# Output weights begun inside the attention, and the last layer's weights and first rows prepared inside the output projection

### What is the reference?

```python
x = x + attn0(layernorm(x)); x = x + ffn0(layernorm(x))
out = softmax(causal(q @ k.T * scale)) @ v           # 32 heads, (4, 512, 32 * 128)
x = x + out.reshape(B, S, H * VD) @ wo.T
h = layernorm(x)
routing = softmax(h[:, 179:-1].mean(1) @ router_W.T + router_b)
base = h @ W.T + b                                   # (1024 -> 1024)
lora = einsum('bser,eor,be->bso', einsum('bsd,erd->bser', h, A), B, routing) * 2
x = x + base + lora
```

### What does the change do?

A new class `OutWeights` holds the projection's weights and turned outputs. Pieces 0 to 2 of `mwd` are loaded in the middle of the attention, piece 3 behind its last unit; their halves are made there, and the first quarter of `OT` for tiles 0 to 2 is turned there. Inside the projection, the last layer's 14 pieces are loaded through three buffers and squared; all squares are summed behind tile 11's products; pieces 0 to 6 are loaded a second time, and the halves of pieces 0 to 3 are made behind tile 12's addition. Rows 0 to 2 are normalized, split and turned there too. The last layer begins with pieces 4 to 13 left to split; its rings for rows are 1, 2 and 3 buffers instead of 3, 3 and 4.

```diff
@@ layers
+            feed.place(right, "N", "right", 0, (3, 3, 4))
...
+        with ExitStack() as late:
+            ow.raw = [late.enter_context(nc.sbuf_tensor(f"rm{i}", [128, 1024], F, side="right")) for i in range(3)]
+            with ExitStack() as outs, ExitStack() as last:
+                ow.place(outs)
+                attention(**g)
+                mid.close()
+                feed.place(last, "N1", "left", 2 * NT, (1, 2, 3))
+                lw.place(lambda name, shape, dt=F: last.enter_context(nc.sbuf_tensor(f"F1_{name}", shape, dt)), 1, a,
+                         [r[:, 0:784] for r in ow.raw])
+                out_projection(**g)
+                outs.close()
+                lora_layer1(**g)
@@ new class OutWeights
+    G = 3
+    EARLY = 4
...
+    def sp_load(self, e, w, kt):
+        w.wait_ge(self.s_ml, kt - 2)
+        e.dma_start(self.raw[kt % 3][:, :].rearrange("p (f n) -> p f n", f=2),
+                    self.mwd[:, :, kt, :].rearrange("f p n -> p f n")).then_inc(self.s_m[kt % 3], 16)
+
+    def act_high(self, e, w, kt):
+        w.wait_ge(self.s_m[kt % 3], 16 * (kt // 3 + 1))
+        e.activation(self.m(0, kt), self.raw[kt % 3][:, :], ACT.Copy, scale=self.ms.col(self.ms.SCALE)).then_inc(self.s_mh, 1)
+
+    def dve_low(self, e, w, kt):
+        w.wait_ge(self.s_mh, kt + 1)
+        e.scalar_tensor_tensor(self.m(1, kt), self.raw[kt % 3][:, :], self.ms.col(self.ms.SCALE), self.m(0, kt),
+                               ALU.mult, ALU.subtract).then_inc(self.s_ml, 1)
+
+    def sp_turn_piece(self, e, j, p):
+
+        e.dma_start_transpose(self.OT[j][:, 2 * p:2 * p + 2, :, :, :].rearrange("p g l k c -> p (g l k) c"),
+                              self.od[j, :, 2 * p:2 * p + 2, :, :].rearrange("p g l c -> p (g l c)")).then_inc(self.s_o[p % 3], 16)
+
+    def sp_turn(self, e, j):
+        e.dma_start_transpose(self.OT[j % 3][:, :, :, :, :].rearrange("p g l k c -> p (g l k) c"),
+                              self.od[j, :, :, :, :].rearrange("p g l c -> p (g l c)")).then_inc(self.s_o[j % 3], 16)
+
+    def pe_turned(self, w, j, kt):
+        p = kt // 4
+        if j < self.G:
+            w.wait_ge(self.s_o[p % 3], 16 * self.G * (p // 3 + 1))
+        else:
+            w.wait_ge(self.s_o[j % 3], 16 * self.G * (1 if j % 3 else 2) + 16 * (j // 3))
@@ Lora (rings of raw weight pieces: 3 for the last layer, 6 before)
+    def sp_load(self, e, w, q):
+        c, k = self.PARTS[q % self.N]
+        p = q - len(self.raw)
+        if 0 <= p < self.again:
+            w.wait_ge(self.s_sq, self.N * self.L + p + 1)
+        elif p >= 0:
+            self.split_done(w, p - self.again)
...
+    def pe_totals(self, e, w, ones, bank):
+
+        w.wait_ge(self.s_sq, self.N * (self.L + 1))
+        for c in range(4):
+            last = min(4 * c + 4, self.N)
+            for n in range(4 * c, last):
+                i = e.matmul(bank[:, c:c + 1], ones[:, :], self.sq[:, n:n + 1], start=n == 4 * c, stop=n == last - 1)
+        i.then_inc(self.s_sum, 1)
@@ attention, loops over u: ScalarE, VectorE, SyncE
+            if NU < u <= NU + 4:
+                ow.act_high(e, w, u - NU - 1)
...
+            if NU < u <= NU + 4:
+                ow.dve_low(e, w, u - NU - 1)
...
+            if u == NU // 2:
+                for kt in range(3):
+                    ow.sp_load(e, w, kt)
+            if u == NU + 2:
+
+                w.wait_ge(s_ot[0], 16 * 15)
+                ow.sp_turn_piece(e, 0, 0)
+                ow.sp_load(e, w, 3)
+                ow.sp_turn_piece(e, 1, 0)
+                ow.sp_turn_piece(e, 2, 0)
@@ out_projection
+    NORMED, TOTALS = 3, 11
...
+            if j == TOTALS:
+                lw.pe_totals(e, w, ones, tot)
...
+        for kt in range(EARLY, 16):
+            ow.act_high(e, w, kt)
+        for n in range(lw.N):
+            lw.act_square(e, w, n)
+            if n in (5, 8, 11):
+                feed.act_high(e, w, N1 + n // 3 - 1)
+        for n in range(4):
+            lw.act_split(e, w, n)
...
+            if NORMED <= j < NORMED + 3:
+                stats(j - NORMED)
+                feed.dve_apply(e, w, N1 + j - NORMED, xb[:, j - NORMED, :])
+            if j == NORMED + 3:
+                stats(3)
+            if j == TOTALS:
+                lw.dve_totals(e, w, tot, s_tot)
+                lw.dve_all_inverses(e, w, 2.0)
+            if j == TOTALS + 1:
+                for n in range(4):
+                    lw.dve_split(e, w, n)
...
+        loads = iter(range(EARLY, 16))
+        ow.sp_load(e, w, next(loads))
         for i in range(2):
             w.wait_ge(s_ot[i], 16 * 16)
-        load_m(0)
-        for p in range(4):
+        for p in range(1, 4):
+            if p == 3:
+                w.wait_ge(ow.s_o[0], 16 * G)
             for j in range(G):
-                e.dma_start_transpose(OT[j][:, 2 * p:2 * p + 2, :, :, :].rearrange("p g l k c -> p (g l k) c"),
-                                      od[j, :, 2 * p:2 * p + 2, :, :].rearrange("p g l c -> p (g l c)")).then_inc(s_o[j], 16)
-                if 4 * p + j + 1 < 16:
-                    load_m(4 * p + j + 1)
-            if p < 3:
-                load_m(4 * p + 4)
+                ow.sp_turn_piece(e, j, p)
+                ow.sp_load(e, w, next(loads))
+        for kt in loads:
+            ow.sp_load(e, w, kt)
...
         for j in range(G, NT):
             w.wait_ge(s_col, j - 2)
-            e.dma_start_transpose(OT[j % 3][:, :, :, :, :].rearrange("p g l k c -> p (g l k) c"),
-                                  od[j, :, :, :, :].rearrange("p g l c -> p (g l c)")).then_inc(s_o[j % 3], 16)
+            ow.sp_turn(e, j)
             if j % 4 == 3 and j + 1 < NT:
                 for t in range(j + 1, j + 5):
                     load_x(t)
+            if j == 4:
+                w.wait_ge(ow.s_ml, 16)
+            if 6 <= j < 9:
+                feed.sp_turn(e, w, N1 + j - 6)
+            if 4 <= j < 9:
+                for n in range(3 * (j - 4), min(3 * (j - 4) + 3, lw.N)):
+                    lw.sp_load(e, w, n)
+            if j in (11, 12):
+                for n in range(2):
+                    lw.sp_load(e, w, lw.N + 2 * (j - 11) + n)
+            if j == 13:
+                for n in range(4, 7):
+                    lw.sp_load(e, w, lw.N + n)
@@ lora_layer1: ScalarE, SyncE (VectorE and GpSimd lose the same steps)
-        for n in range(2):
-            lw.act_square(e, w, n)
-        feed.act_high(e, w, N1 + 0, h0)
-        for n in range(2, 4):
-            lw.act_square(e, w, n)
-        for n in range(4):
-            lw.act_split(e, w, n)
-        feed.act_high(e, w, N1 + 1)
-        for n in range(4, 8):
-            lw.act_square(e, w, n)
         for n in range(4, 8):
             lw.act_split(e, w, n)
-        feed.act_high(e, w, N1 + 2)
+        feed.act_high(e, w, N1 + 3)
         for n in range(8, 12):
-            lw.act_square(e, w, n)
-        for n in range(8, 12):
-            lw.act_split(e, w, n)
-        for n in range(12, 14):
-            lw.act_square(e, w, n)
-        for n in range(12, 14):
             lw.act_split(e, w, n)
         keep(0)
         keep(1)
-        feed.act_high(e, w, N1 + 3)
+        for n in range(12, 14):
+            lw.act_split(e, w, n)
...
-        for n in range(6):
-            lw.sp_load(e, w, n)
-        feed.sp_turn(e, w, N1 + 0)
-        feed.sp_turn(e, w, N1 + 1)
+        lw.sp_load(e, w, lw.N + 7)
         e.dma_start(bias[:, :], a["b1"].partition_broadcast(128)).then_inc(lw.s_bias, 16)
         e.dma_start(mean[:, :], a["cst"][:, C_MEAN:C_N]).then_inc(lw.s_bias, 16)
-        for n in range(6, lw.N):
-            lw.sp_load(e, w, n)
-            if n == 7:
-                feed.sp_turn(e, w, N1 + 2)
+        for n in range(8, lw.N):
+            lw.sp_load(e, w, lw.N + n)
         feed.sp_turn(e, w, N1 + 3)
```

More of the change, by code:

```diff
@@ L121, in __init__, with place @@
         self.s_ft = [sem(f"ft{i}") for i in range(4)]
-    def place(self, ctx, name, side):
+    def place(self, ctx, name, side, first, rings):
         def sb(what, shape, dt=F):
             return ctx.enter_context(self.nc.sbuf_tensor(f"{name}_{what}", shape, dt, side=side))
-        self.hb = [sb(f"h{i}", [128, D]) for i in range(3)]
-        self.hl = [sb(f"hl{i}", [128, 2 * D], H16) for i in range(3)]
-        self.hT = [sb(f"hT{i}", [128, 2 * KD, 128], H16) for i in range(4)]
+        self.first = first
+        self.hb = [sb(f"h{i}", [128, D]) for i in range(rings[0])]
+        self.hl = [sb(f"hl{i}", [128, 2 * D], H16) for i in range(rings[1])]
+        self.hT = [sb(f"hT{i}", [128, 2 * KD, 128], H16) for i in range(rings[2])]
@@ L131, in halves, with at, before, wait_free @@
+    def at(self, ring, n):
+        return ring[(n - self.first) % len(ring)]
+    def before(self, ring, n):
+        m = n - len(ring)
+        return m if m >= self.first else None
     def halves(self, n):
-        t = self.hT[n % 4]
+        t = self.at(self.hT, n)
         return t[:, 0:KD, :], t[:, KD:2 * KD, :]
```

(239 more changed lines are left out.)

36 lines of the change are left out of this document (9 added, 27 removed).

### Where does the old version spend its time?

One profiled execution on the slowest core, in us unless ns is written; L12 is line 12 of the kernel. 1 busy time (PEld: TensorE's weight loads), 2 busy tenths in 40 slices (PEclk: granted clock), 3 DMA queues, 4 the chain that ended last, 5 costly groups with the idle time before them and its releaser, 6 DMA issues. The chain is left out here.

```text
span 1760.7 us, 32183 instructions
## 1 busy us (share of the span) xinstructions
PE 1594.6 (91%) x12482; PEld 980.2 (56%) x12482; DVE 1029.3 (58%) x2772; ACT 877.4 (50%) x1670; POOL 810.9 (46%) x705
## 2 busy tenths in 40 slices
PE   5898489899778999999999999779999999489998
PEld 5566255555444677777777777534444444255554
DVE  5698366776576888888888888641100000344433
ACT  4774431221465999999999999730000000331110
POOL 2222334444563888888888888700000000243440
PEclk8899799999899999999999999889999999689999
DMA  9673534553541999999999999994434220433231
GB/s 328 209 257 117 145 91 96 144 144 96 120 92 32 173 176 197 173 188 185 183 188 171 194 170 186 186 261 143 98 84 96 48 48 1 131 79 84 72 81 75
DMA packets 556568, 244.04 MB, mean 139 GB/s; under 512 B 502016, under 2 KB 532736, under 8 KB 556032
## 3 DMA queue, kind: packets, MB, share of 16 engines
q1 hardware_dynamic: 556416, 241.98, 60.2%
HBM read 67.88 MB, written 48.23 MB: 66 GB/s over the span
## 5 line engine op out<-in xcount | busy, mean ns | idle before, releaser
L1695 POOL TENSOR_TENSOR xb<-xb 128x1280 f16<-128x1280 f32 x128 | 335.7, 2623 | 4.0 <-ACT xb L1587 4.0
L1579 ACT ACTIVATE xb<-D_S,D_sv,qw_c 128x512 f32<-128x512 f32 (+3 forms) x512 | 289.8, 624 | 2.7 <-DVE D_sv L1641 2.6
L48 PE MATMUL F_o<-F_wh,N_hT 128*128 128x384 f16 (+1 forms) x768 | 256.3, 334 | 6.5 <-DVE F_wl L899 6.5
L92 POOL TENSOR_SCALAR mv<-mv 128x1 f32<-128x1 f32 x64 | 26.8, 418 | 507.0 <-DVE mv L87 506.0
L49 PE MATMUL F_o<-F_wl,N_hT 128*128 128x384 f16 (+1 forms) x768 | 256.4, 334 | 0.0
L50 PE MATMUL F_o<-F_wh,N_hT 128*128 128x384 f16 (+1 forms) x768 | 256.0, 333 | 0.0
L1632 DVE TENSOR_REDUCE D_S<-D_S 128x1 f32<-128x512 f32 (+3 forms) x512 | 227.8, 491 | 21.5 <-PE D_S L1538 21.0
L48 PE MATMUL E_o<-E_mh,E_ot 128*128 128x512 f16 x512 | 195.7, 382 | 15.5 <-DVE E_ml L1803 11.4
L859 ACT ACTIVATE F_junk<-F_raw 128x768 f32<-128x768 f32 (+2 forms) x28 | 22.8, 814 | 362.0 <-DMA F_raw<-in_w 360.9
L50 PE MATMUL E_o<-E_mh,E_ot 128*128 128x512 f16 x512 | 195.8, 382 | 0.0
L49 PE MATMUL E_o<-E_ml,E_ot 128*128 128x512 f16 x512 | 195.7, 382 | 0.0
(11 more groups left out here) (212 smaller groups left out, 3599.5 us busy)
## 6 DMA issues: line engine op xcount, KB each, us to landing
A_wo<-in_wo SPq DMA_DIRECT2D x16, 1024.0 KB, 6.0
od<-D_os SPq DMA_DIRECT2D x32, 512.0 KB, 4.5
mwd<-A_mst SPq DMA_DIRECT2D x32, 256.0 KB, 2.5
xd<-xb SPq DMA_DIRECT2D x16, 512.0 KB, 4.0
E_rm<-mwd SPq DMA_DIRECT2D x16, 512.0 KB, 5.0
xb<-xd SPq DMA_DIRECT2D x16, 512.0 KB, 5.8
out_x<-xb SPq DMA_DIRECT2D x16, 512.0 KB, 3.4
xb<-in_x SPq DMA_DIRECT2D x6, 1024.0 KB, 19.2
```

What stands on the lines that cost most here:

```text
L48: e.matmul(out, a[0], b[0], start=start, stop=False, **kw)
L1579: m = e.activation(p[:, AT[i]:AT[i] + N], Sb[n % 4][:, c:c + N], ACT.Exp, scale=qw.col(qw.NEG, g), bias=s[:, 7 - i:8 - i])
L1695: e.tensor_tensor(P2[u % 3][:, 1280:2560], P[u % 3][:, :], P2[u % 3][:, 0:1280], ALU.subtract).then_inc(s_pl, 1)
```

### What were the times without the change?

| | |
|---|---|
| measured, median of 3 | 1768.78 us (1764.72 to 1769.34) |
| profiled execution | 1762.44 us, span 1760.7 us |
| TensorE busy | 1594.6 us, 91% of the span |
| projection's first and last matmul starts | 1155.4 and 1495.2 us |
| VectorE adds one half of a tile's projection (L1810) | 745 ns, twice for a tile |
| VectorE's low halves of four weight pieces (L899) | 3.87 us |
| `mwd` piece, DMA issue to landing | 5.0 us |

### What did the forecast say?

TensorE bounds the kernel while fed and is starved at both block borders; 33 us at the last layer's start plus 5 at the projection's start less 11 at tile 13 saves 27 us, giving 1741 us, range 1730 to 1752.

### What happened to the run time?

Faster: a run takes 1.5% less time than it did.

The changed kernel takes 1741.56 us (median of 4, 1738.84 to 1743.4) against 1768.57 us (median of 4): a ratio of 0.985, 95% interval 0.9829 to 0.9871. The profiled execution's span is 1737.1 us, 23.6 us less than the 1760.7 us of before.

The account below looks back on a forecast made before the run.

Parts of the forecast that it names:

- last layer's start: First four column chunks of tiles 0 and 1 in the last layer: 55.4 us before, about 22 after, saving 33 us.
- border into the projection: At the projection's start, the 11.4 us wait for the first low half goes, but not whole: gain 5 us.
- early loads in the attention: Loads in the attention, together with the smaller rings, should cost a few us at most, since TensorE's order is kept.
- tile 13's turn held by a load: In the projection, piece 3's second load waits for piece 0's split, so tile 13 can't be turned two tiles ahead: 11 us lost.
- the 2 to 4 us for a low clock and the small buffers: At the last layer's start, 2 to 4 us for a lower clock and pieces still coming through three buffers.
- its lower clock: In the projection, beyond TensorE's stand of about 10 us at tile 13, 1 to 2 us more at a lower clock.
- a delay of some 3 us: ScalarE meets piece 3 ahead of its last attention output, delaying the last store and the border by some 3 us.
- a wait of 11.4 us: At the projection's start, the wait for the first low half, 11.4 us, which goes, but not whole.

### Why was the prediction right in its time, and which steps missed?

The kernel got 1.5% faster, 1768.57 to 1741.56 us, because the last layer's squares, sums, scales and first rows now run beside the output projection's products. Before, TensorE waited 27.6 us for squares at the last layer's start, with the clock at 0.76 on average over that stretch; the last layer's first three tiles took 79.7 us from the projection's last addition and now take 38.05. The forecast of 1741 us rested on that mechanism, but its terms missed and cancelled; that it met the time within 1 us is luck:

| step | forecast | the two traces |
|---|---|---|
| last layer's start | -33 us | -41.6 us |
| border into the projection | -5 us | -4.6 us |
| early loads in the attention | none in the sum | +1.5 us |
| attention begins later | none | +3.1 us |
| tile 13's turn held by a load | +11 us | +13.0 us |
| the sums among the projection's products | not seen | +4.8 us |
| the rest of the projection | none | +0.2 us |
| sum | -27 us | -23.6 us |

The medians are 27.0 us apart, as forecast, and the two profiled executions 23.6 us.

**Last layer's start: right mechanism, wrong at both ends.** The forecast set 55.4 us before against 22 us after, for the 96 matmuls of the first two column chunks of tiles 0 and 1. But the 55.4 us, read up to 1551.0 us in the trace before, hold only 81 of the 96; all of them took 58.9 us. After the change they took 17.6 us: 0.164 us a matmul instead of the 0.172 that the forecast took from a window whose clock was 0.91, a border of 1.9 us instead of 2.5, and nothing of the 2 to 4 us for a low clock and the small buffers. So the 96 matmuls gave 41.3 of the 41.6 us, where the forecast had 33. Of the 41.6 us, 28.7 are idle time (30.6 less 1.9). The other 12.9 are busy time: the same 96 matmuls were busy for 23.0 us before, at a clock of 0.68, and for 15.75 after, and the rest is the sums' own passes, which moved into the projection. With the splits of the first four weight pieces and their second loads left in the last layer, the three tiles took 47.7 us: 31.9 us of the 41.6 are the squares, sums, scales and rows, 9.7 the early splits. Rows and squares were not tried apart; the trace before puts 27.6 us of waits on the squares.

**Tile 13: right mechanism, its lower clock too small.** In SyncE's order a weight load that needs a split stood ahead of the next tile's turn, the transposing DMA of its inputs. The split follows tile 12's addition, so the load was issued 2.4 us after that addition began and the turn behind it. TensorE stood for 10.1 us, where the forecast had about 10, and ran on at half clock; that cost 2.9 us, where the forecast had 1 to 2 and took 1. With this one load moved behind the turn, tile 13 took 20.65 us instead of 33.75, and the kernel's ratio to before fell from 0.985 to 0.9768. The Trainium skill, in "DMA: Bandwidth & Descriptors", section "Anatomy of one DMA — SWDGE (gpsimd) path", says that DMA engines do not wait on semaphores, the issuing sequencer does ahead of dispatch; the trace of this queue agrees, with the turn, which itself needed no split, issued 0.42 us after the held load.

**The sums: the step that was not seen.** The change also moves 14 one-column fp32 products, the sums of the squares, into the projection, behind the products of tile 11. The forecast left them out. They took 3.0 us and 1.8 us more at a lower clock; with one product of 14 columns tile 12 took 20.92 us instead of 25.5.

**Early output weights: the border's gain was met by a sum that lacked a term, and the attention's price was left out.** The forecast took a delay of some 3 us from a wait of 11.4 us, which leaves 8.4, and yet put the gain at 5. The delay is there: ScalarE's last output starts 3.55 us behind VectorE's last normalization instead of 0.46, as it stands for 4.25 us ahead of the last early piece. The term that was not named is the 2.9 us from that output's start to the first product, which stay although the early weights are ready; 3.55 and 2.9 make the 6.5 us of the border, 11.1 before. With the early weights taken out again, the attention's score products spanned 568.7 us, as before the change (568.9), against 570.4 with them, and 570.4 to 570.8 in three further kernels that have them: the loads cost 1.7 us. Of that, 1.3 us is one wait of TensorE just behind three of the loads, where ScalarE waited 2.56 us for a transpose that SyncE issues in the same queue. The four kernels with these loads all have this wait, of 1.3 to 1.5 us; the two without them have none there. In time, taking the early weights out gave a ratio of 0.9874 instead of 0.985, which their intervals do not part.

**Left open: 3.1 us ahead of the attention.** Its first score product began at 558.7 us in the one trace before and at 561.8 after. In four further traces with the same work ahead of it, it began at 560.0 to 563.4 us, a spread as wide as the difference; whether the change has a part in it was not tried.

### What carries over to other kernels?

When preparation moves from a starved stage into a busy one, go through each in-order queue of the busy stage and ask of each added wait what stands behind it: here one load's wait cost 13.0 us, and the four early splits that the loads served gave 9.7. Price small products put between large ones by their passes and by the clock behind them: here 3.0 and 1.8 us. Read a stage's gain between the same two points of the work before and after, and count the products in the window: one that held 81 of 96 made the old stage 3.5 us too short. Set idle time and busy time side by side, since the lower clock was some 7 of the 41.6 us that the fed stage won back.

### What did the runs show of the hardware?

The granted clock fell although the profile shows TensorE without a pause: over 1412 to 1416 us it is busy for 4.00 of 4.00 us, 28 of its passes one column wide, and over the next 4 us the clock is 0.58, with 512-column matmuls starting 0.43 us apart instead of 0.215 (the levels of 1.2 and 2.4 GHz). With the same sums in one product of 14 columns, two passes, it stayed at 1.00. The Trainium skill, in "TensorE: Matmul & The Clock Gate", section "Part 1: The HAM clock gate", says that "the default state is throttled, and activity releases the throttle"; here the clock fell in the middle of what the profile shows as work, so these rows do not bear that sentence out as it stands, and the measurement decides. Whether the number of passes or their width lowers the clock, these runs do not part.
